# Weighting the experts' rows where they are stored, instead of where they are mixed

## The chip, the cores and the metric

The kernel runs on one core of one Trainium2 chip. The metric is the device time of one execution in microseconds (us), from the chip, not from a simulator. Engines are named as in the profile: PE (TensorE), DVE (VectorE), ACT (ScalarE), POOL (GpSimd) and SP (SyncE, which here only issues DMAs).

## What is computed

The program is a decoder of two layers on 4096 tokens of 256 numbers (16 sequences of 256). The change lies in the first layer's feed-forward part, a mixture of 8 experts with the best 2 for each token, and in the sum of its result into `x` at the start of the part that follows it:

```python
logits = xt @ gate_w.T                                   # 4096 x 8
probs = softmax(logits)
top_w, top_i = top_k(probs, 2)
top_w = top_w / (top_w.sum(axis=-1, keepdims=True) + 1e-09)
h = gelu(einsum('td,ndh->tnh', xt, w1) + b1)             # hidden 1024
out_all = einsum('tnh,nhd->tnd', h, w2) + b2
sel = take_along_axis(out_all, top_i[:, :, None], axis=1)
out = (sel * top_w[:, :, None]).sum(axis=1)
x = x + out
x = x + time_and_channel_mix(layernorm(x))               # the next part
```

## The kernel before

`X` holds all 4096 tokens in SBUF (128 partitions, 32 tiles of 256 numbers) from start to end. The parts run one after the other, each with its own semaphores: `decay_attention`, `causal_attention`, `experts_ffn`, `time_channel_mix`, `biased_attention`, `float8_ffn`. Within a part each engine has one instruction stream written out in order, and semaphores join the streams.

`experts_ffn` first normalises each token, stores the normalised tokens to HBM (`moe_tokens`) and computes the gate's logits. DVE then picks the two experts of each token and gives each of the 8192 (token, choice) pairs a place in a list in which each expert's rows stand together, padded to 71 blocks of 128 rows. To turn that list round (which token stands at a place?) it builds one-hot matrices for 8 tiles at a time (`at_row`, `at_blk`, the latter multiplied by the token's number less 2048), and PE sums their products into one PSUM area, `p_y[:, 0:71]` (line 1794). One DVE instruction (line 2009) adds 2048 and writes the row numbers `source_i`. At the same time the weights `wt` (partition, choice, tile) come from the softmax terms (lines 2012 to 2019), after the first group's rows have been copied.

The experts then run over 43 groups: 28 of two blocks, 15 of one. For group j:

- POOL gathers the group's rows of `moe_tokens` by indirect DMA, one for each block (`gx`, line 1718), up to 4 groups ahead (`RING` = 4). SP loads the expert's two matrices of 1 MB each, up to 4 groups ahead.
- PE transposes the rows (`p_t`, line 1815), multiplies with w1 (`p_h`, line 1828; four steps, the last two of which wait for ACT to have emptied a bank), transposes the rows of group j+1, then waits for `gy_ready` of group j-1, since there is one output bank `p_y`, and multiplies with w2 (line 1838; each pair of its matmuls waits for its Gelu).
- ACT applies Gelu (line 1886). In group j, after its first Gelu step, it waits for `gy_ready` of group j-1 and issues the store of that group's rows to `moe_rows_out` (line 1875).
- DVE copies the transposed rows of group j+1 (line 2006), waits for `y_ready` and adds the bias b2 on the way from PSUM to `gy` (line 2031).

`time_channel_mix` runs 16 turns of 256 tokens. POOL gathers each token's two rows from `moe_rows_out` into `got` (four indirect DMAs a turn, line 2223, three turns ahead), and DVE's `combine` multiplies each by its weight and adds it to `X`:

```python
for k in range(2):
    for t in range(TB):
        last = dve.scalar_tensor_tensor(tile_of(X, n, t), got[:, s, k, t, :], wt[:, k, bass.ds(TB * n + t, 1)],
                                        tile_of(X, n, t), ALU.mult, ALU.add)
        chain.done(last)
    chain.wait()
```

After it DVE measures the sums (`measure_x`), from which POOL, ACT and PE prepare the turn after next.

Of the kernel before, what the change touches and what calls it, by code (L numbers as in the profile page):

```python
# [5 lines left out]
F32 = mybir.dt.float32  # L6
# [1510 lines left out]
def experts_ffn(nc, ins, X, place_i, wt, rows_out, kv_all, sh):  # L1517
# [3 lines left out]

    tokens = nc.dram_tensor("moe_tokens", (B * S, D), F32, kind="Internal").ap()
    with Phase(nc, "moe") as ph:
        ident, minus_half = sh.ident, sh.minus_half[:, 0, :]
# [44 lines left out]
        owner_i = ph.sb("owner_i", [P, NG], I32)  # L1569
        place = ph.sb("place", [P, 2, NT])  # L1570
        blk = ph.sb("blk", [P, 2, NT])
        row = ph.sb("row", [P, 2, NT])
# [21 lines left out]
        names = ("warm_set wkv_in kv_proj kv_read set_up measured var_eps rstd_ready normed turned_x xT_ready logits lg_read "  # L1594
                 "gap_ready exp_ready both_ready counted owned hot hot_read source_ready gT_turned gT_ready hidden gelu_ready y_ready gy_ready "
                 "chain_v chain_p stood_p").split()
        s_ = {n: ph.sem(n) for n in names}
        stored_x = [ph.sem(f"stored_x{i}") for i in range(2)]
        fed = [ph.sem(f"loaded_w{i}") for i in range(RING)]
        drawn = [ph.sem(f"loaded_gx{i}") for i in range(RING)]  # L1600
        kept = [ph.sem(f"kept{i}") for i in range(2)]
        cx_in = [ph.sem(f"cx_in{i}") for i in range(4)]
# [17 lines left out]
        def first_row(j):  # L1620

            return 2 * P * j if tiles(j) == 2 else P * (j + NPAIR)

        def earlier(j, n):
# [51 lines left out]
        def _(pool):  # L1676
# [25 lines left out]
            chain.done(pool.tensor_copy(ramp_h[:, :], ramp[:, :]))  # L1702
            chain.wait()
            chain.done(pool.tensor_copy(token_h[:, :], token[:, :]))
            chain.wait()
# [5 lines left out]
            for i in range(2):  # L1711
                pool.wait_ge(stored_x[i], 16 * B // 2)
            for j in range(NG):
                if j >= RING:
                    pool.wait_ge(s_["gT_turned"], j - RING + 1)
                for t in range(tiles(j)):
                    n = first_row(j) // P + t
                    pool.indirect_dma_start(gx[:, j % RING, t, :], None, tokens,  # L1718
                                            bass.IndirectOffsetOnAxis(ap=source_i[:, n:n + 1], axis=0)).then_inc(drawn[j % RING], 16)
            pool.drain()  # L1720
            for i in range(2):
# [3 lines left out]
        def _(pe):  # L1725
# [65 lines left out]
            for g in range(2 * NT // 8):  # L1791
                pe.wait_ge(s_["hot"], g + 1)
                for n in range(8):
                    last = pe.matmul(p_y[:, 0:NBLK], at_row[:, g % 4, n, :], at_blk[:, g % 4, n, :],
                                     start=(g == 0 and n == 0), stop=(8 * g + n == 2 * NT - 1))
                last.then_inc(s_["hot_read"], 1)
                if g < 7:
                    project_context(9 + g)
            for u in range(16, EARLY):
                project_context(u)  # L1800
            pe.wait_ge(s_["source_ready"], 1)

            def drawn_by(j, r, i):

                if tiles(j) == 2:
                    return 32 * i + 32
                return 32 * ((NPAIR - 1 - r) // RING + 1) + 16 * ((j - NPAIR) // RING + 1)

# [35 lines left out]
        def _(act):  # L1844
# [33 lines left out]
            for j, r, i in groups(act):  # L1878
                width = tiles(j) * P
                e = expert_of(act, j)  # L1880
                for n in range(HC // 2):
# [7 lines left out]
                    if n == 0 and earlier(j, 1):  # L1889
                        store(j - 1, (r - 1) % RING)  # L1890
            store(NG - 1, (NG - 1) % RING)

        @block.vector
        def _(dve):
# [113 lines left out]
            dve.wait_ge(s_["hot_read"], 2 * NT // 8)  # L2008
            dve.tensor_scalar(source_i[:, :], p_y[:, 0:NBLK], float(MID), None, ALU.add).then_inc(s_["source_ready"], 1)
            read_rows(0, 0)  # L2010
# [7 lines left out]
            for k in range(2):  # L2018
                chain.done(dve.tensor_tensor(wt[:, k, :], wt[:, k, :], wsum[:, :], ALU.mult))
            chain.done(dve.tensor_copy(place_i[:, :, :], place[:, :, :]))  # L2020
            chain.close()

            for j, r, i in groups(dve):
                e = expert_of(dve, j)
                if not isinstance(j, int) or j < NG - 1:
                    read_rows(j + 1, (r + 1) % RING)
                dve.wait_ge(s_["y_ready"], j + 1)
                if earlier(j, 2):
                    dve.wait_ge(kept[r % 2], 16 * (RING // 2 * i + r // 2))
                for t in range(tiles(j)):  # L2030
                    last = dve.tensor_tensor(gy[:, r % 2, t, :], p_y[:, t * D:(t + 1) * D], b2[:, bass.ds(e, 1), :].rearrange("p a d -> p (a d)"), ALU.add)  # L2031
                last.then_inc(s_["gy_ready"], 1)
# [12 lines left out]
def time_channel_mix(nc, ins, X, place_i, wt, rows_out, kv_all, sh):  # L2045
# [5 lines left out]
    with Phase(nc, "mix") as ph:  # L2051
# [471 lines left out]
        def _(dve):  # L2523
# [14 lines left out]
            def combine(n, s, h):  # L2538

                dve.wait_ge(fetched[s], 64 * h + 64)  # L2540
                for k in range(2):
                    for t in range(TB):
                        last = dve.scalar_tensor_tensor(tile_of(X, n, t), got[:, s, k, t, :], wt[:, k, bass.ds(TB * n + t, 1)],
                                                        tile_of(X, n, t), ALU.mult, ALU.add)
                        chain.done(last)
                    chain.wait()
# [376 lines left out]
```

## Time and profile before

| | |
|---|---|
| Time, median of 3 runs | 1962.32 us (1961.99 to 1964.51) |
| The profiled execution's own time | 1964.35 us |
| Its span, first to last instruction | 1962.2 us |
| Busy share: PE, DVE, ACT, POOL | 87%, 62%, 57%, 31% |
| Mean granted clock of TensorE | 0.956 |
| `experts_ffn`, about | 417 to 1021 us |
| its groups, about | 508 to 1020 us |
| `time_channel_mix`, from about | 1022 us |

The span of the profiled execution is the distance from its first to its last instruction; what its own time has beside that, 2.15 us, lies around it. Positions below are in us from the start of the span. Busy time is the time in which an engine's instructions ran, so a share of 100% over a stretch means that the engine had no gap in it.

### The profile page before, as it was taken

How to read it: one execution, taken by the hardware profiler on the slowest of the kernel's cores; microseconds unless marked ns; L12 is line 12 of the kernel's file. 1: busy time of each engine (PE TensorE's matmuls, PEld its weight loads, DVE VectorE, ACT ScalarE, POOL GpSimd, SP SyncE). 2: the span in 40 equal slices, each digit the busy share in tenths (PEclk: the TensorE clock that was granted, in tenths of full speed). 3: DMA queues.
4: the chain of work that ended last, by engine and by line, in shares of the span. 5: the costliest groups of instructions: out<-in, count | busy, mean ns of one | idle time of the engine just before them, and what ended most of it. 6: DMA issues, size and time to landing. Idle time of an engine off the chain costs nothing. (4 is left out here: it accounts for less than half of the span.)

```text
span 1962.2 us, 40701 instructions
## 1 busy us (share of the span) xinstructions
PE 1700.4 (87%) x13407; PEld 1390.9 (71%) x13412; DVE 1223.2 (62%) x4212; ACT 1116.5 (57%) x2552; POOL 616.6 (31%) x783
## 2 busy tenths in 40 slices
PE   6677777779999999999988999999995999999963
PEld 5455555557788888889976877777774777777742
DVE  6689999957311111110107899899964988888756
ACT  2289999932222222222326666566643888888855
POOL 3333232321211111100114666666632122222217
PEclk9889999979999999999999999999997999999985
DMA  3100100025855565647955000000002111111002
GB/s 118 47 26 18 26 24 20 2 76 186 265 184 192 172 199 164 205 160 236 324 173 172 22 22 22 19 15 22 22 1 66 41 34 34 34 34 34 2 1 86
DMA packets 111695, 171.96 MB, mean 88 GB/s; under 512 B 6832, under 2 KB 86576, under 8 KB 110864
## 3 DMA queue, kind: packets, MB, share of 16 engines
q1 hardware_dynamic: 95248, 142.55, 22.1%
q0 software_dynamic: 6480, 17.70, 3.1%
q10 hardware_dynamic: 9776, 9.31, 1.4%
q8 instruction: 101, 1.65, 0.4%
q14 instruction: 90, 0.74, 0.1%
HBM read 143.45 MB, written 26.08 MB: 86 GB/s over the span
## 5 line engine op out<-in xcount | busy, mean ns | idle before, releaser
L1886 ACT ACTIVATE moe_hT<-moe_p_h,lane_a 128x256 f32<-128x256 f32 (+1 forms) x344 | 131.5, 434 | 370.8 <-PE moe_p_h L1828 370.8
L1828 PE MATMUL moe_p_h<-moe_gT,moe_w 128*128 128x256 f32 (+1 forms) x1376 | 255.7, 344 | 0.8 <-issue 0.8
L1838 PE MATMUL moe_p_y<-moe_w,moe_hT 128*128 128x256 f32 x1136 | 252.3, 379 | 0.0
L1828 PEld LDWEIGHTS moe_p_h<-moe_gT,moe_w 128*128 128x128 f32 x1376 | 227.3, 192 | 25.4 <-issue 1.0
L1336 ACT ACTIVATE xb_pr<-xb_sc,xb_nmax 128x256 f32<-128x256 f32 x512 | 221.1, 501 | 38.8 <-DVE xb_nmax L1393 38.7
L1838 PEld LDWEIGHTS moe_p_y<-moe_w,moe_hT 128*128 128x128 f32 x1136 | 212.5, 190 | 27.1
L1393 DVE CUSTOM_DVE_ANT_0 xb_sc<-xb_p_s,xb_neg 128x256 f32<-128x256 f32 x512 | 187.1, 419 | 54.1 <-PE xb_p_s L1202 52.6
L837 ACT ACTIVATE xa_pr<-xa_sc,xa_nmax 128x256 f32<-128x256 f32 (+1 forms) x512 | 204.1, 453 | 17.5 <-DVE xa_nmax L917 17.1
L1718 POOL DMA_INDIRECT moe_gx<-moe_tokens,moe_source_i x71 | 67.5, 951 | 456.0 <-PE moe_p_t L1815 400.1
L2031 DVE TENSOR_TENSOR moe_gy<-moe_p_y,lane_a 128x256 f32<-128x256 f32 x71 | 27.5, 421 | 229.0 <-PE moe_p_y L1838 229.0
L2006 DVE COPY moe_gT<-moe_p_t 128x512 f32<-128x512 f32 (+1 forms) x43 | 25.7, 599 | 231.9 <-PE moe_p_t L1815 231.9
L1214 PE MATMUL xb_p_p<-ident,xb_pr 128*128 128x128 f32 x1024 | 144.6, 279 | 25.4 <-DVE xb_prT L1402 17.8
L917 DVE CUSTOM_DVE_ANT_0 xa_sc<-xa_p_s,xa_neg 128x256 f32<-128x256 f32 (+1 forms) x512 | 151.6, 352 | 10.7 <-PE xa_p_s L669 9.2
L1214 PEld LDWEIGHTS xb_p_p<-ident,xb_pr 128*128 128x128 f32 x1024 | 111.8, 141 | 53.1 <-ACT xb_pr L1336 27.6
L681 PE MATMUL xa_p_p<-ident,xa_pr 128*128 128x128 f32 x768 | 118.6, 283 | 20.9 <-DVE xa_prT L926 14.9
L2311 PE MATMUL mix_p_kv<-mix_fv,mix_hid_sq 128*128 128x256 f32 x512 | 115.7, 379 | 1.7 <-ACT mix_hid_sq L2520 1.7
L681 PEld LDWEIGHTS xa_p_p<-ident,xa_pr 128*128 128x128 f32 x768 | 84.5, 144 | 44.9 <-ACT xa_pr L837 24.2
L2388 PE MATMUL mix_p_h<-mix_mixed,mix_fk 128*128 128x256 f32 x512 | 113.6, 380 | 0.0
L2388 PEld LDWEIGHTS mix_p_h<-mix_mixed,mix_fk 128*128 128x128 f32 x512 | 97.8, 191 | 13.5
L2311 PEld LDWEIGHTS mix_p_kv<-mix_fv,mix_hid_sq 128*128 128x128 f32 x512 | 96.0, 190 | 14.5 <-ACT mix_hid_sq L2520 2.1
L1402 DVE COPY xb_prT<-xb_p_p 128x512 f32<-128x512 f32 x128 | 87.7, 685 | 1.7 <-PE xb_p_p L1214 1.6
L1318 ACT ACTIVATE xb_prT<-xb_p_p 128x512 f32<-128x512 f32 x128 | 74.9, 585 | 15.8 <-PE xb_p_p L1214 15.8
(343 smaller groups left out, 3436.0 us busy)
## 6 DMA issues: line engine op xcount, KB each, us to landing
moe_w<-in_L_ffn_w_dram SPq DMA_DIRECT2D x86, 1024.0 KB
moe_rows_out<-moe_gy ACTq DMA_DIRECT2D x28, 256.0 KB
xb_kv<-moe_w SPq DMA_DIRECT2D x18, 256.0 KB, 2.1
X<-in_x_dram SPq DMA_DIRECT2D x4, 1024.0 KB, 9.8
xa_ctx<-in_ctx_turned_dram SPq DMA_DIRECT2D x16, 256.0 KB, 3.1
moe_tokens<-moe_XN_s SPq DMA_DIRECT2D x16, 256.0 KB, 2.2
xb_k_in<-xb_kv SPq DMA_DIRECT2D x16, 256.0 KB
xb_v_in<-xb_kv SPq DMA_DIRECT2D x16, 256.0 KB
```

Source lines behind the costliest of these rows:

```text
L681: last = pe.transpose(p_p[m % 2][:, (e * TB + kt) * P:(e * TB + kt + 1) * P], pr[:, m % RB, e, kt * P:(kt + 1) * P], ident[:, :])
L837: last = act.activation(pr[:, n % RB, e, 0:width], sc[:, n % RB, e, 0:width], ACT.Exp, bias=nmax[:, n % RB, e:e + 1], scale=-1.0)
L917: last = dve.tensor_tensor_reduce(out=sc[:, n % RB, e, 0:keys(t)], in0=scored_in(n, e), in1=neg[:, s, t, 0:keys(t)], scale=1.0, scalar=3e3 ...
L1214: last = pe.transpose(p_p[m % 2][:, (e * TB + kt) * P:(e * TB + kt + 1) * P], pr[:, m % RB, e, kt * P:(kt + 1) * P], ident[:, :])
L1336: last = act.activation(pr[:, n % RB, e, :], sc[:, n % RB, e, :], ACT.Exp, bias=nmax[:, n % RB, e:e + 1], scale=-1.0)
L1393: last = dve.tensor_tensor_reduce(out=sc[:, n % RB, e, :], in0=scored_in(n, e), in1=neg[:, s, t, :], scale=1.0, scalar=3e38, op0=ALU.add, ...
L1402: dve.tensor_copy(*turned_unit(m)).then_inc(s_["p_copied_v"], 1)
L1828: last = pe.matmul(p_h[n % 3][:, k * width:(k + 1) * width], w1[:, r, ic, (2 * n + k) * P:(2 * n + k + 1) * P], gT[:, r % 2, ic, 0:width], ...
L1838: last = pe.matmul(p_y[:, t * D:(t + 1) * D], hT[:, hc, t * P:(t + 1) * P], w2[:, r, hc, :], start=(hc == 0), stop=(hc == HC - 1))
L1886: last = act.activation(hT[:, 2 * n + k, 0:width], p_h[n % 3][:, k * width:(k + 1) * width], ACT.Gelu, bias=b1[:, bass.ds(e * HC + 2 * n + ...
L2311: last = pe.matmul(p_kv[:, t * D:(t + 1) * D], hid_sq[:, hc, t * P:(t + 1) * P], fv[:, hc, :], start=(hc == 0), stop=(hc == HC - 1))
L2388: last = pe.matmul(p_h[m % 2][:, k * S:(k + 1) * S], fk[:, ic, (2 * m + k) * P:(2 * m + k + 1) * P], mixed2[:, 0, ic, :], start=(ic == 0), ...
```

## The change

Each expert's output row is multiplied by its weight before it is stored, so that the mixing stage only adds. For that the weight must stand beside the row in the list's order. `weights`, a new tensor in HBM with one number for each token and choice, is filled by one DMA from `wt`, and POOL gathers from it one number for each row of a block, with indirect DMAs beside those of the rows. To know which of a token's two choices stands at a place, the one-hot products of the two choices now go to two PSUM areas; the token code has no zero (codes from 0 up are raised by one), so that a zero says "not this choice".

```diff
+    weights = nc.dram_tensor("moe_weights", (2 * B * S, 1), F32, kind="Internal").ap()
...
+        weighed = [ph.sem(f"loaded_gw{i}") for i in range(RING)]
...
 pool (set-up)
+            chain.done(pool.tensor_scalar(token_up[:, :], token[:, :], 0.0, None, ALU.is_ge))
+            chain.wait()
+            chain.done(pool.tensor_tensor(token[:, :], token[:, :], token_up[:, :], ALU.add))
+            chain.wait()
...
 pool (groups)
+            def draw_weights(j):
+                if j >= RING:
+                    pool.wait_ge(s_["gy_ready"], j - RING + 1)
+                for t in range(tiles(j)):
+                    n = first_row(j) // P + t
+                    pool.indirect_dma_start(weight[:, j % RING, t:t + 1], None, weights,
+                                            bass.IndirectOffsetOnAxis(ap=weight_i[:, n:n + 1], axis=0)).then_inc(weighed[j % RING], 16)
             for j in range(NG):
                 (gather the rows of group j)
+                if j == RING - 1:
+                    pool.wait_ge(s_["places_ready"], 1)
+                    pool.wait_ge(s_["loaded_back"], 16)
+                    for i in range(RING):
+                        draw_weights(i)
+                elif j >= RING:
+                    draw_weights(j)
...
 tensor
-                    last = pe.matmul(p_y[:, 0:NBLK], at_row[:, g % 4, n, :], at_blk[:, g % 4, n, :],
-                                     start=(g == 0 and n == 0), stop=(8 * g + n == 2 * NT - 1))
+                    k, at = divmod(8 * g + n, NT)
+                    last = pe.matmul(p_y[:, k * NBLK:(k + 1) * NBLK], at_row[:, g % 4, n, :], at_blk[:, g % 4, n, :],
+                                     start=(at == 0), stop=(at == NT - 1))
...
 scalar (after the four Gelu steps of group 0)
+                if isinstance(j, int) and j == 0:
+                    act.wait_ge(s_["weights_ready"], 1)
+                    with nc.allow_non_contiguous_dma(reason="one weight per token and choice"):
+                        act.dma_start(weights.rearrange("(k t p) a -> p (k t a)", k=2, p=P), wt[:, :, :].rearrange("p k t -> p (k t)")).then_inc(s_["loaded_back"], 16)
...
 vector
-            dve.tensor_scalar(source_i[:, :], p_y[:, 0:NBLK], float(MID), None, ALU.add).then_inc(s_["source_ready"], 1)
+            step(dve.tensor_copy(codes[:, :, :], p_y[:, 0:2 * NBLK].rearrange("p (k n) -> p k n", k=2)))
+            step(dve.tensor_tensor(code[:, :], codes[:, 0, :], codes[:, 1, :], ALU.add))
+            step(dve.tensor_scalar(code_up[:, :], code[:, :], 0.0, -1.0, ALU.is_gt, ALU.mult))
+            step(dve.scalar_tensor_tensor(source[:, :], code[:, :], float(MID), code_up[:, :], ALU.add, ALU.add))
+            dve.tensor_copy(source_i[:, :], source[:, :]).then_inc(s_["source_ready"], 1)
+            step(dve.tensor_scalar(code_up[:, :], codes[:, 1, :], 0.0, float(B * S), ALU.not_equal, ALU.mult))
+            dve.tensor_tensor(weight_i[:, :], source[:, :], code_up[:, :], ALU.add).then_inc(s_["places_ready"], 1)
             read_rows(0, 0)
...
             (after wt and place_i)
+            dve.sem_inc(s_["weights_ready"], 1)
...
                 (in each group, after read_rows(j + 1))
+                dve.wait_ge(weighed[r], drawn_by(j, r, i))
+                for t in range(tiles(j)):
+                    last = dve.tensor_scalar(b2_w[:, r % 2, t, :], b2[:, bass.ds(e, 1), :]..., weight[:, r, t:t + 1], None, ALU.mult)
+                last.then_inc(s_["bias_ready"], 1)
+                dve.wait_ge(s_["bias_ready"], j + 1)
                 dve.wait_ge(s_["y_ready"], j + 1)
...
-                    last = dve.tensor_tensor(gy[:, r % 2, t, :], p_y[:, t * D:(t + 1) * D], b2[:, bass.ds(e, 1), :]..., ALU.add)
+                    last = dve.scalar_tensor_tensor(gy[:, r % 2, t, :], p_y[:, t * D:(t + 1) * D], weight[:, r, t:t + 1], b2_w[:, r % 2, t, :], ALU.mult, ALU.add)
...
 time_channel_mix, vector, combine
                 for k in range(2):
-                    for t in range(TB):
-                        last = dve.scalar_tensor_tensor(tile_of(X, n, t), got[:, s, k, t, :], wt[...], tile_of(X, n, t), ALU.mult, ALU.add)
-                        chain.done(last)
+                    chain.done(dve.tensor_tensor(X[:, bass.ds(TB * n, TB), :], X[:, bass.ds(TB * n, TB), :], got[:, s, k, :, :], ALU.add))
                     chain.wait()
```

In `wt` a partition's 64 weights stand next to each other (256 bytes). In `weights` the number of choice k, tile t, partition p stands at 4096 k + 128 t + p, so two neighbours in a partition land 512 bytes apart.

## Rows read from the trace of the kernel before

**Rows 1.** The page, DMA queues: packets, MB, share of 16 engines' span.
```profile
q1 hardware_dynamic: 95248, 142.55, 22.1%
...
q10 hardware_dynamic: 9776, 9.31, 1.4%
```

**Rows 2.** Windows: stretch, length, busy PE, PEld, DVE, ACT, POOL; PEclk, DMA share, GB/s.
```profile
510.00:515.00 5.00, 5.00 (x17) 4.08 (x17) 1.67 (x8) 2.12 (x3) 3.78 (x5) 0.66 0.77 231
520.00:530.00 10.00, 10.00 (x48) 8.81 (x47) 0.76 (x2) 1.58 (x5) 1.17 (x2) 1.00 0.87 290
530.00:540.00 10.00, 10.00 (x50) 8.80 (x49) 0.69 (x1) 2.03 (x5) 1.89 (x2) 1.00 0.60 205
1100.00:1400.00 300.00, 275.52 (x1284) 234.05 (x1283) 274.85 (x485) 189.04 (x358) 188.88 (x182) 0.99 0.07 20
```

**Rows 3.** Timeline from `source_i` to group 0: start, length, instruction, idle before and releaser.
```profile
502.89 0.23 DVE L2009 TENSOR_SCALAR moe_source_i<-moe_p_y 128x71 uint32<-128x71 f32 x1 [0.55 <-PE moe_p_y L1794]
...
504.94 0.95 POOL L1718 DMA_INDIRECT moe_gx<-moe_tokens,moe_source_i  x1 [0.30 <-issue]
...
508.29 0.63 PE L1815 MATMUL moe_p_t<-ident,moe_gx 128*128 128x128 f32 x4 [1.90 <-DMA moe_gx<-moe_tokens,moe_source_i]
...
509.75 8.83 PE L1828 MATMUL moe_p_h<-moe_gT,moe_w 128*128 128x256 f32 x32 [0.83 <-issue]
...
510.62 0.19 DVE L2015 TENSOR_TENSOR moe_wsum<-wt 128x32 f32<-128x32 f32 x1
510.84 0.18 DVE L2016 TENSOR_SCALAR moe_wsum<-moe_wsum 128x32 f32<-128x32 f32 x1
```

**Rows 4.** Timeline of groups 0 and 1.
```profile
517.95 2.30 ACT L1886 ACTIVATE moe_hT<-moe_p_h,lane_a 128x256 f32<-128x256 f32 x6 [3.14 <-PE moe_p_h L1828]
...
525.76 7.07 PE L1828 MATMUL moe_p_h<-moe_gT,moe_w 128*128 128x256 f32 x32
526.07 0.76 DVE L2031 TENSOR_TENSOR moe_gy<-moe_p_y,lane_a 128x256 f32<-128x256 f32 x2 [6.33 <-PE moe_p_y L1838]
...
529.51 0.84 ACT L1886 ACTIVATE moe_hT<-moe_p_h,lane_a 128x256 f32<-128x256 f32 x2 [0.87 <-PE moe_p_h L1828]
...
533.10 7.07 PE L1838 MATMUL moe_p_y<-moe_w,moe_hT 128*128 128x256 f32 x32
```

**Rows 5.** DMA queues in 1019.3 to 1022.5 us: the last store alone.
```profile
q10 hardware_dynamic: 144, 0.13, 12.0%
```

**Rows 6.** DMA in 1007.20 to 1007.26 us: small packets alone.
```profile
DMA packets 3, 0.00 MB, mean 0 GB/s; under 512 B 3, under 2 KB 3, under 8 KB 3
...
q10 hardware_dynamic: 3, 0.00, 2.8%
```

**Rows 7.** The page, DMA issues: count, KB each, us to landing.
```profile
xb_kv<-moe_w SPq DMA_DIRECT2D x18, 256.0 KB, 2.1
```

**Rows 8.** Timeline of the expert part's first stage, where POOL sets up.
```profile
429.67 0.73 DVE L91 TENSOR_SCALAR moe_XN_s<-X,moe_aggr,moe_rstd 128x256 f32<-128x256 f32 x2 [0.66 <-POOL moe_rstd L85]
...
432.60 1.06 PE L1734 MATMUL moe_p_t<-ident,moe_XN_s 128*128 128x128 f32 x4
```

**Rows 9.** DVE's groups, 1100 to 1400 us: busy, mean ns; idle before, releaser.
```profile
L2543 DVE SCALAR_TENSOR_TENSOR X<-mix_got,wt,X 128x256 f32<-128x256 f32 x44 | 28.5, 688 | 7.4 <-DMA mix_got<-moe_rows_out,mix_which 7.0
```

**Rows 10.** Timeline of the mixing stage, DVE.
```profile
1045.12 1.79 DVE L2543 SCALAR_TENSOR_TENSOR X<-mix_got,wt,X 128x256 f32<-128x256 f32 x4
...
1151.83 0.69 DVE L2664 TENSOR_TENSOR mix_dif<-mix_xc 128x512 f32<-128x512 f32 x1 [0.16 <-ACT mix_xc L2497]
...
1152.70 1.67 DVE L2535 SCALAR_TENSOR_TENSOR mix_mixed<-mix_dif,lane_b,mix_xc 128x256 f32<-128x256 f32 x4 [0.17 <-DVE mix_dif L2664]
...
1165.98 0.69 DVE L2624 TENSOR_TENSOR mix_mixed_out<-mix_gated,mix_inv 128x512 f32<-128x512 f32 x1
...
1172.46 2.90 DVE L2543 SCALAR_TENSOR_TENSOR X<-mix_got,wt,X 128x256 f32<-128x256 f32 x4 [1.21 <-DMA mix_got<-moe_rows_out,mix_which]
...
1198.26 2.84 DVE L2543 SCALAR_TENSOR_TENSOR X<-mix_got,wt,X 128x256 f32<-128x256 f32 x4 [0.48 <-DMA mix_got<-moe_rows_out,mix_which]
```

More of the change, by code:

```diff
@@ L1570, in experts_ffn @@
         place = ph.sb("place", [P, 2, NT])
+        token_up = ph.sb("token_up", [P, NT])
+        codes = ph.sb("codes", [P, 2, NBLK])
+        code = ph.sb("code", [P, NBLK])
+        code_up = ph.sb("code_up", [P, NBLK])
+        source = ph.sb("source", [P, NBLK])
+        weight_i = ph.sb("weight_i", [P, NBLK], U32)
+        weight = ph.sb("weight", [P, RING, 2])
+        b2_w = ph.sb("b2_w", [P, 2, 2, D])
         blk = ph.sb("blk", [P, 2, NT])
@@ L1594, in experts_ffn @@
         names = ("warm_set wkv_in kv_proj kv_read set_up measured var_eps rstd_ready normed turned_x xT_ready logits lg_read "
-                 "gap_ready exp_ready both_ready counted owned hot hot_read source_ready gT_turned gT_ready hidden gelu_ready y_ready gy_ready "
+                 "places_ready weights_ready loaded_back bias_ready gap_ready exp_ready both_ready counted owned hot hot_read source_ready gT_turned gT_ready hidden gelu_ready y_ready gy_ready "
                  "chain_v chain_p stood_p").split()
@@ L1622, in first_row, with drawn_by @@
             return 2 * P * j if tiles(j) == 2 else P * (j + NPAIR)
+        def drawn_by(j, r, i):
+            if tiles(j) == 2:
+                return 32 * i + 32
+            return 32 * ((NPAIR - 1 - r) // RING + 1) + 16 * ((j - NPAIR) // RING + 1)
         def earlier(j, n):
@@ L1801, in _ @@
             pe.wait_ge(s_["source_ready"], 1)
[L1803 to L1807, printed above, removed]
             def turn_rows(j, r, i):
@@ L2020, in _ @@
             chain.done(dve.tensor_copy(place_i[:, :, :], place[:, :, :]))
+            chain.wait()
+            dve.sem_inc(s_["weights_ready"], 1)
             chain.close()
@@ L2026, in _ @@
                     read_rows(j + 1, (r + 1) % RING)
+                dve.wait_ge(weighed[r], drawn_by(j, r, i))
+                for t in range(tiles(j)):
+                    last = dve.tensor_scalar(b2_w[:, r % 2, t, :], b2[:, bass.ds(e, 1), :].rearrange("p a d -> p (a d)"), weight[:, r, t:t + 1], None, ALU.mult)
+                last.then_inc(s_["bias_ready"], 1)
+                dve.wait_ge(s_["bias_ready"], j + 1)
                 dve.wait_ge(s_["y_ready"], j + 1)
@@ L2030, in _ @@
                 for t in range(tiles(j)):
-                    last = dve.tensor_tensor(gy[:, r % 2, t, :], p_y[:, t * D:(t + 1) * D], b2[:, bass.ds(e, 1), :].rearrange("p a d -> p (a d)"), ALU.add)
+                    last = dve.scalar_tensor_tensor(gy[:, r % 2, t, :], p_y[:, t * D:(t + 1) * D], weight[:, r, t:t + 1], b2_w[:, r % 2, t, :], ALU.mult, ALU.add)
                 last.then_inc(s_["gy_ready"], 1)
@@ L2541, in combine @@
                 for k in range(2):
-                    for t in range(TB):
-                        last = dve.scalar_tensor_tensor(tile_of(X, n, t), got[:, s, k, t, :], wt[:, k, bass.ds(TB * n + t, 1)],
-                                                        tile_of(X, n, t), ALU.mult, ALU.add)
-                        chain.done(last)
+                    chain.done(dve.tensor_tensor(X[:, bass.ds(TB * n, TB), :], X[:, bass.ds(TB * n, TB), :], got[:, s, k, :, :], ALU.add))
                     chain.wait()
```

## The prediction

> **What bounds the kernel now.** I read four views: the windows, to see which engine has no gap in each stage; the timeline where the groups start, to see what group 0 and group 1 wait for; the DMA queues in small windows, for the cost of a packet; and the mixing stage's DVE groups, waits and timeline. In the groups PE has no gap at all: 10.00 of 10 us in both stretches, and DVE and POOL have under 2 us of work in each [rows 2]. Whatever is added to DVE or POOL there costs nothing unless PE comes to wait for it. In the mixing stage DVE is busy 274.85 of 300 us and PE 275.52 [rows 2]. What DVE waits for there by name is almost only the gathered rows: 7.0 us, right ahead of the instruction that the change replaces [rows 9].
>
> **What it removes: the weighting in `combine`.** Four multiply-adds of 128x256 with one semaphore wait between them take 1.79 us when nothing disturbs them [rows 10]. The new form is two additions of 128x512, 0.69 us each, with a wait of 0.17 between: 1.55 [rows 10]. So 0.24 us less a turn. In most turns the four take 2.84 to 2.90, 1.05 us more, while POOL's own work runs; both forms read two SBUF operands, so I leave those 1.05 in. Over the 300 us the mean is 688 ns each, 2.75 a turn [rows 9]; were the clash to vanish with the change, the gain would be 2.75 - 1.55 = 1.20 a turn. How much of 0.24 reaches the end? If DVE set the pace alone, 16 x 0.24 = 3.8 us. But the gathered rows are late too: `mixed_out` ends at 1166.67, and through PE, ACT and POOL the fetch lands for the addition at 1198.26, 31.6 us on, in a turn of 25.8 (1172.46 to 1198.26) [rows 10]. DVE is busy from the addition at 1172.46 through to its next `mixed_out`, some 20 us. The loop addition, `mixed_out`, fetch, addition is thus two turns long and holds one addition, so 0.12 a turn arrives. I take **-2.2 us** (14 turns at 0.12 and the first two in full), with ends 0 (the fetch's chain takes it all) and -19 (16 x 1.20).
>
> **What it adds ahead of the groups.** `source_i` was one DVE instruction of 0.23 us; PE's turn waits for the rows gathered from it, idle 1.90 us at 508.29 [rows 3]. Now it is five in a chain: the copy of 142 columns at some 0.3, then four at the step of small dependent instructions, 0.22 (510.62 to 510.84) [rows 3]: 0.3 + 4 x 0.22 = 1.18, so **+0.95 us**, all on the path (ends 0.8 and 1.3). The two further ones, 0.44 us, fall in the time in which DVE waits for the gather. POOL's two set-up instructions, some 0.7 us, delay the root that DVE waits for at 429.67; PE takes that tile at 432.60, 2.2 us after DVE ends [rows 8]: 0, and if that cover were gone 0.7. PE's one-hot products are as many and as wide as before: 0. Eight more semaphores to clear: taken as 0, at most 0.5.
>
> **What it adds in the groups.** 71 small gathers at 0.95 us and 0.30 between are 1.25 x 2 = 2.5 us of POOL in the 14.1 us of PE's two sets of products for a pair (7.07 twice) [rows 3, 4]; they wait for the output of four groups back, so from group 4 on they are three groups early. DVE's two bias products (0.73, as L91's pair [rows 8]) lie before `y_ready`, where DVE waits 6.33 us [rows 4]; the multiply-add in place of the addition is some 0.05 longer, and PE asks for it only 6.3 us later (526.83 to 533.10). All 0 while PE multiplies with w1 in between.
>
> **The table of weights: what is late in group 0.** The store of `wt` is issued by ACT after group 0's last Gelu, at 520.25 [rows 4]. Call T its time from issue to landing. Only then does POOL draw group 0's two blocks (2.2 us), the second landing 2.4 us after its issue ends (505.89 to 508.29 [rows 3]). DVE forms the bias (0.73, and 0.1 for a wait) and the rows (0.9). So `gy` of group 0 is ready at 520.25 + T + 6.35 = 526.6 + T, where it was ready at 526.83. Behind DVE's wait stand only this `gy` and the copy of group 2's rows, behind POOL's the draws up to group 3 and the rows of group 4, all wanted later. PE needs it at 533.10 [rows 4]: 6.5 us of cover. ACT stands at the same semaphore, to issue the store of group 0, so the Gelus of 529.51 and later start only then; with the issue and one Gelu step of 0.84, less what PE does meanwhile with the first step's result, I count 0.7 us more. The stall is T - 5.8.
>
> What is T? Nothing like it is in the trace. The destination's neighbours are 512 bytes apart, so each of 8192 numbers is a run of its own, 512 for each of 16 DMA engines. That runs become packets the page shows: 28 stores of 256 rows and 15 of 128 are 9088 rows, and with 16 closing packets for each of 43 stores 9776 [rows 1]. The cost of a packet I bound by two rows. The last store took 12.0% of 16 x 3.2 us for 144 packets, 43 ns each, at 1 KB [rows 5]. Three packets under 512 bytes took 2.8% of 16 x 0.06 us: 9 ns each, but those are a transfer's closing marks [rows 6]. Both far from a 4-byte write to HBM; I take the middle, 26 ns: 13.3 us, and 2.1 for the fixed part (a 256 KB store lands in 2.1 [rows 7]). The engines are also loading experts: 0.87 busy in 520 to 530 and 0.60 after [rows 2], some 12.3 us of work up to 536, in packets of 73 ns (22.1% of 16 x 1962.2 over 95248 [rows 1]). If the small packets take turns with those, up to all of that work comes ahead; I add half, 6. T = 21.5, **stall +15.7 us**. The ends: 512 x 9 + 2.1 = 6.7 (stall 0.9) and 512 x 43 + 2.1 + 12.3 = 36.4 (stall 30.6). If T is under 5.8 the stall is nothing.
>
> The Trainium skill speaks against this store ("DMA: Bandwidth & Descriptors", Rules for kernel authors): a strided last dimension lowers to one descriptor per element. Its page "VectorE: DVE Perf Modes", The three transpose paths, puts a plain DMA that transposes by strides at 19 times the crossbar's, of which it gives 1309 ns for 128x128. By that, an estimate from the page: 24.9 us for 16384 elements, 12.4 for these 8192, a stall of 6.6 and a sum of some 1969. No row here shows an element-wise transfer.
>
> **The clock after the stall.** After the gap before 508.29 the first 32 products took 8.83 us where later ones take 7.07, at a granted clock of 0.66 over 510 to 515 [rows 2, 3, 4]. That is partly time at 1.2 in place of 2.4 GHz. A stall of over 10 us should bring that again: **+1.8 us** (0 to 3.5).
>
> **Sum.** -2.2 + 0.95 + 15.7 + 1.8 = +16.25. The profiled execution's 1964.35 (span 1962.2 and 2.15 around it) goes to 1980.6; it lies 2.03 above the median of 1962.32, and against the median the forecast is **1978.6 us**.
>
> **Rivals.**
> A, the table is there in time: packets at 9 to 14 ns, no turns taken, T under 9.2. Sum against the median 1962.3 - 2.2 + 0.95 + 0.9 to 5.2 (the stall, with the clock's 1.8 at the upper end) = 1962.0 to 1966.2, so no measurable loss; it ends on the other side. For it: the 9 ns of [rows 6] and 4 bytes are little beside 1 KB. Against: each needs its own read and write and goes to HBM. It decides at T = 9.2, where the loss is 3.9 us. Chance 0.15.
> B, the addition in the mixing stage stops clashing with POOL and DVE alone sets the pace: -19 in place of -2.2, 1961.8. For it: 1.05 us of each 2.9 is clash [rows 10]. Against: two operands in SBUF as before, and the fetch loop. Chance 0.05, with a short table store in it some times, then faster by up to 15.
> C, the table takes longer still: the store's packets are made one after another, or each waits for a whole expert's packet; at 73 + 43 ns a packet T = 61.5, stall 55.7, sum 2018.6. For it: 87% busy engines at the issue [rows 2]. Against: that load ends when PE stalls, as the next is asked for by `y_ready`. Chance 0.08.
> My forecast has the remaining 0.72.
>
> **How the numbers follow.** The forecast's own ends: the sum with T = 9.2 and 36.4, 1966 to 1993.5. To leave out no more than 2 in 10 the range takes in most of A: 1962 to 1994. About 0.2% (3.9 us) is what a measurement can tell from no change. Faster: part of B and the lowest of A, 0.05. Same: most of A, part of B, 0.15. Slower: the forecast, C and the rest of B, 0.80.
>
> **What the profile after would show.** One wait of PE of 8 to 30 us ahead of line 1838's counterpart in group 1, and no other gap up to the end of the groups; queue q10 with 8192 + 16 packets more, nearly all under 512 bytes, between about 521 and 543; PE's idle before 508.29 grown from 1.90 to some 2.85; the two additions at 1.55 us undisturbed and 2.5 disturbed; the mixing turns shorter by 0.1 to 0.3 us. I am wrong if PE has no gap in group 1 (then A), if the packet count does not grow by one for each number, if the granted clock does not fall after the stall, or if the time moves in a stage that I priced at 0, such as the single-block groups, where POOL and the DMA engines have least room.

## The result and the profile after

The changed kernel takes **1987.33 us** (median of 4 runs, 1980.84 to 1990.12) against 1962.15 (1961.95 to 1964.51, 4 runs) for the kernel before on the same chip: a ratio of 1.0113, 95% interval 1.0098 to 1.0129. It is 25 us slower. The forecast was 1978.6, the range 1962 to 1994. The profiled execution took 1990.12, its span 1988.3, with a mean granted clock of 0.952 (0.956 before).

The page's busy times and queues, where q1 and q10 answer to [rows 1]:

```profile
PE 1702.3 (86%) x13412; PEld 1391.5 (70%) x13412; DVE 1243.8 (63%) x4257; ACT 1116.1 (56%) x2552; POOL 685.4 (34%) x856
...
q1 hardware_dynamic: 95248, 142.55, 22.0%
q10 hardware_dynamic: 17984, 9.34, 2.9%
...
moe_w<-in_L_ffn_w_dram SPq DMA_DIRECT2D x86, 1024.0 KB, 8.6
```

The last line is for the expert loads: 86 of 1 MB, 8.6 us from issue to landing in the median. The bytes are nearly the same, but q10 has 17984 - 9776 = 8208 packets more: one for each of 8192 numbers, and 16 closing ones.

The timeline of groups 0 and 1, which answers to [rows 3, 4] (start, length, instruction; in brackets the idle time before it and what ended it):

```profile
502.94 0.20 DVE L2049 CAST moe_source_i<-moe_source 128x71 uint32<-128x71 f32 x1
...
507.93 1.09 PE L1847 MATMUL moe_p_t<-ident,moe_gx 128*128 128x128 f32 x4 [2.60 <-DMA moe_gx<-moe_tokens,moe_source_i]
...
509.85 9.46 PE L1860 MATMUL moe_p_h<-moe_gT,moe_w 128*128 128x256 f32 x32 [0.83 <-issue]
...
519.58 0.40 ACTq L1926 DMA_DIRECT2D moe_weights<-wt  x1
...
526.49 7.07 PE L1860 MATMUL moe_p_h<-moe_gT,moe_w 128*128 128x256 f32 x32
527.48 0.38 SPq L1671 DMA_DIRECT2D moe_w<-in_L_ffn_w_dram  x1
527.96 0.41 SPq L1672 DMA_DIRECT2D moe_w<-in_L_ffn_w_dram  x1
...
533.39 0.60 PE L1847 MATMUL moe_p_t<-ident,moe_gx 128*128 128x128 f32 x4
...
552.85 0.94 POOL L1740 DMA_INDIRECT moe_weight<-moe_weights,moe_weight_i  x1 [39.43 <-DMA moe_weights<-wt]
...
557.21 0.88 DVE L2080 SCALAR_TENSOR_TENSOR moe_gy<-moe_p_y,moe_weight,moe_b_w 128x256 f32<-128x256 f32 x2
...
558.14 9.22 PE L1870 MATMUL moe_p_y<-moe_w,moe_hT 128*128 128x256 f32 x32 [24.15 <-DVE moe_gy L2080]
```

Read it from below. PE stood 24.15 us ahead of group 1's products with w2 and was released by DVE's `gy`. `gy` had waited for the first draw of weights. That draw had stood on POOL for the table's store, issued at 519.58. By name, PE waits for DVE; the cause is a DMA three links back. The page's group of those products says that this happens once and never again in 43 groups (idle before them in total, and the part of the releaser):

```profile
L1870 PE MATMUL moe_p_y<-moe_w,moe_hT 128*128 128x256 f32 x1136 | 254.5, 381 | 24.1 <-DVE moe_gy L2080 24.1
```

The queues while the store was under way (519.5 to 553 us; the issues give KB each and us to landing):

```profile
DMA packets 10516, 3.38 MB, mean 101 GB/s; under 512 B 8264, under 2 KB 10176, under 8 KB 10516
...
q10 hardware_dynamic: 8208, 0.03, 93.7%
q1 hardware_dynamic: 2308, 3.35, 50.4%
...
moe_w<-in_L_ffn_w_dram SPq DMA_DIRECT2D x2, 1024.0 KB, 25.2
moe_weights<-wt ACTq DMA_DIRECT2D x1, 32.0 KB, 32.5
```

And four of them inside it, 528 to 532 us, when the two expert loads of 527.48 and 527.96 had been issued:

```profile
DMA packets 1220, 0.00 MB, mean 1 GB/s; under 512 B 1220, under 2 KB 1220, under 8 KB 1220
...
q10 hardware_dynamic: 1220, 0.00, 202.4%
```

In these 4 us not one packet of q1 ended, and in the next 4 two did, beside 1492 of q10. The packets of 4 bytes moved 1 GB/s meanwhile, and the two loads took 24.1 and 26.3 us to land in place of the median of 8.6. (A share above 100% I take to be packets of one engine that overlap in the record.)

How the store's own 8208 packets spread over its time (packets of q10 that ended in each stretch): none from 519.5 to 522, 3365 from 522 to 525, 4502 from 525 to 540, 247 from 540 to 545 and 94 from 545 to 553.

The mixing stage, which answers to [rows 9, 10]: DVE's group over 1120 to 1420 us (busy, mean ns; idle before), then two turns of the timeline.

```profile
L2591 DVE TENSOR_TENSOR X<-X,mix_got 128x512 f32<-128x512 f32 x24 | 25.3, 1054 | 7.5 <-DMA mix_got<-moe_rows_out,mix_which 7.0
```
```profile
1058.10 1.42 DVE L2591 TENSOR_TENSOR X<-X,mix_got 128x512 f32<-128x512 f32 x2 [6.56 <-DMA mix_got<-moe_rows_out,mix_which]
...
1199.94 2.52 DVE L2591 TENSOR_TENSOR X<-X,mix_got 128x512 f32<-128x512 f32 x2 [0.94 <-DMA mix_got<-moe_rows_out,mix_which]
...
1225.90 1.42 DVE L2591 TENSOR_TENSOR X<-X,mix_got 128x512 f32<-128x512 f32 x2 [0.51 <-DMA mix_got<-moe_rows_out,mix_which]
```

Where the span's 26.1 us lie, from stage lengths in the two timelines (the second to the fourth line lie within the fifth):

| stretch | before | after | difference |
|---|---|---|---|
| up to group 0's first product | 509.75 | 509.85 | +0.1 |
| group 0's first 32 products | 8.83 | 9.46 | +0.6 |
| PE's gap in group 1 | none | 24.15 | +24.15 |
| the 32 products behind it | 7.07 | 9.22 | +2.15 |
| groups in all (first product to last `gy`) | 509.4 | 536.5 | +27.1 |
| mixing stage (first `mix_which` to last `scale_z`) | 433.3 | 430.6 | -2.7 |
| behind it, up to the end | 506.3 | 507.9 | +1.6 |

The last line is of parts that the change does not touch, and stages vary by as much between executions (experiments 4 and 8).

### The profile page after: what moved, and what is told of

Same layout as the page of the kernel before. It is cut to its first block and busy times, and to the rows that moved or that the text cites. A ratio compares the mean times of both kernels' runs of the same rounds, so it can differ in the third digit from the quotient of the medians.

```text
span 1988.3 us, 40844 instructions
## 1 busy us (share of the span) xinstructions
PE 1702.3 (86%) x13412; PEld 1391.5 (70%) x13412; DVE 1243.8 (63%) x4257; ACT 1116.1 (56%) x2552; POOL 685.4 (34%) x856
## 3 DMA queue, kind: packets, MB, share of 16 engines
q10 hardware_dynamic: 17984, 9.34, 2.9%
## 5 line engine op out<-in xcount | busy, mean ns | idle before, releaser
L1870 PE MATMUL moe_p_y<-moe_w,moe_hT 128*128 128x256 f32 x1136 | 254.5, 381 | 24.1 <-DVE moe_gy L2080 24.1
L1740 POOL DMA_INDIRECT moe_weight<-moe_weights,moe_weight_i x71 | 66.9, 943 | 360.1 <-DVE moe_gy L2080 298.4
L2080 DVE SCALAR_TENSOR_TENSOR moe_gy<-moe_p_y,moe_weight,moe_b_w 128x256 f32<-128x256 f32 x71 | 31.8, 480 | 204.1 <-issue 129.0
```

The lines of the kernel that those rows point to most:

```text
L1870: last = pe.matmul(p_y[:, t * D:(t + 1) * D], hT[:, hc, t * P:(t + 1) * P], w2[:, r, hc, :], start=(hc == 0), stop=(hc == HC - 1))
```

## The experiments

The theory after the result: the whole loss is the table's store, which lands 33 us after its issue, and most of that is the price of 8192 separate 4-byte writes. Rivals: the store is short and only kept waiting by the expert loads beside it; or the loss has a second source in the new draws, the bias products or the longer chain; or the mixing stage, too, has lost what it should have won.

**1. `quiet_stores`: the store by itself.** The kernel before, with five stores of `wt` in the mixing stage, where the DMA engines are 7% busy [rows 2]. SP waits for each before it issues the next.

```diff
+sp.dma_start(scratch[0].rearrange("(n p) a -> p (n a)", p=P), flat_wt).then_inc(tried, 16)
+sp.wait_ge(tried, 16)
+sp.dma_start(scratch[1].rearrange("(n p q) a -> p n (q a)", p=P, q=16)[:, :, 0], flat_wt).then_inc(tried, 16)
...
+sp.dma_start(scratch[2].rearrange("(p n q) a -> p n (q a)", p=P, q=2)[:, :, 0], flat_wt).then_inc(tried, 16)
...
+sp.dma_start(scratch[3].rearrange("(p n) a -> p (n a)", p=P), flat_wt).then_inc(tried, 16)
...
+sp.dma_start(scratch[4].rearrange("(n p) a -> p (n a)", p=P), flat_wt).then_inc(tried, 16)
```

> The kernel before, with five stores of the 8192 weights to tensors that nobody reads, issued by SP one after another (each waits for the one before) in the mixing stage, where the DMA engines are 0.07 busy: (1) the change's own order, neighbours 512 bytes apart, partitions 4 bytes apart; (2) the same order with every number in a 64-byte line of its own; (3) every partition's numbers in a region of its own, 8 bytes apart; (4) every partition's 64 numbers together, 256 bytes; (5) the first again. If the packets cost so much by themselves (my theory now, 512 a DMA engine at some 60 ns): (1), (2), (3) and (5) all 25 to 33 us, (4) about 2 us. If most of the 32.5 us came from taking turns with the experts' loads: (1) and (5) 7 to 15 us. If what costs is that 16 partitions write into one 64-byte line: (1) and (5) near 30, (2) and (3) 15 or less.

SP's waits in that stretch (total, times, longest us; a wait stands at the line behind its store, so L2166 is the first store's, L130 the fifth's):

```profile
SPq L2170 <- DMA tried<-wt: 42.4, 1, 42.4
SPq L2166 <- DMA tried<-wt: 26.3, 1, 26.3
SPq L130 <- DMA tried<-wt: 25.8, 1, 25.8
SPq L2168 <- DMA tried<-wt: 17.4, 1, 17.4
SPq L2172 <- DMA tried<-wt: 1.1, 1, 1.1
```

With hardly anything beside it, the change's own order takes 26 us, twice. No expected pattern came out whole: with one price for every write the first three would be alike, and if only lines of 64 bytes that 16 partitions share were dear, the third would take 15 or less. The bytes are not the price: the same 32 KB with each partition's 64 numbers in one run take 1.1. Nor is the number of packets alone: 8192 in each of the first three layouts, and 26.3, 17.4 (a 64-byte line for each number) and 42.4 (each partition writes its own region, 8 bytes apart). The stores also held up the mixing stage's row gathers, landing up to 33.7 us after their issue in place of some 3, and the kernel took 2013.83 us (one run) against 1963.24, 50 us more.

**2. `row_table`: the change, with its table contiguous.** Each partition's 64 numbers are one run of 256 bytes, and DVE works out the other index with three more small operations.

```diff
-act.dma_start(weights.rearrange("(k t p) a -> p (k t a)", k=2, p=P), wt[:, :, :].rearrange("p k t -> p (k t)"))
+act.dma_start(weights.rearrange("(p n) a -> p (n a)", p=P), wt[:, :, :].rearrange("p k t -> p (k t)"))
...
-step(dve.tensor_scalar(code_up[:, :], codes[:, 1, :], 0.0, float(B * S), ALU.not_equal, ALU.mult))
-dve.tensor_tensor(weight_i[:, :], source[:, :], code_up[:, :], ALU.add)
+step(dve.tensor_scalar(code_up[:, :], codes[:, 1, :], 0.0, float(NT), ALU.not_equal, ALU.mult))
+step(dve.tensor_scalar(code[:, :], source[:, :], 1.0 / P, -0.498, ALU.mult, ALU.add))
+step(dve.tensor_scalar(code[:, :], code[:, :], ROUND, -ROUND, ALU.add, ALU.add))
+step(dve.scalar_tensor_tensor(code[:, :], code[:, :], -float(2 * NT * P - 1), code_up[:, :], ALU.mult, ALU.add))
+dve.scalar_tensor_tensor(weight_i[:, :], source[:, :], float(2 * NT), code[:, :], ALU.mult, ALU.add)
```

> The change with the table kept as wt has it, number n of partition p at 64 p + n: one packet of 256 bytes a partition, three more small DVE instructions for the places. If the whole loss is the wait for the table's store: PE has no gap in group 1, and the time is before + 1.1 (source_i's chain) - 2.9 (mixing) = about 1960.3, ratio to before 0.998 to 1.000. If the small gathers, POOL or the bias products cost anything in the 43 groups, it stays 3 us or more above before (over 1965). If the two additions gain nothing, 1963.

```profile
522.22 0.35 ACTq L1925 DMA_DIRECT2D moe_weights<-wt  x1
...
527.61 0.94 POOL L1740 DMA_INDIRECT moe_weight<-moe_weights,moe_weight_i  x1 [10.84 <-DMA moe_weights<-wt]
...
532.00 0.88 DVE L2082 SCALAR_TENSOR_TENSOR moe_gy<-moe_p_y,moe_weight,moe_b_w 128x256 f32<-128x256 f32 x2
...
536.47 7.07 PE L1870 MATMUL moe_p_y<-moe_w,moe_hT 128*128 128x256 f32 x32
```

1964.17 us (12 runs) against 1963.24 (23), ratio 1.0001 (0.999 to 1.0012). The table lands in 4.7 us, `gy` is ready at 532.9, 3.6 us before PE's products, which have no idle time before them; the groups take 509.3 us, as before the change (509.4). The draws, the bias products and the multiply-adds are all still there. So the store's layout is the whole of the 25 us to within some 2, and everything else that the change adds in the groups costs nothing. It does not beat the kernel before, and the 1960.3 that was expected lies just below the interval (from 1961.3).

**3. `adds_only`: the mixing part alone.** `combine` gets the two additions and nothing else changes, so the weights are left out of the sum.

```diff
-for t in range(TB):
-    last = dve.scalar_tensor_tensor(tile_of(X, n, t), got[:, s, k, t, :], wt[:, k, bass.ds(TB * n + t, 1)],
-                                    tile_of(X, n, t), ALU.mult, ALU.add)
-    chain.done(last)
+chain.done(dve.tensor_tensor(X[:, bass.ds(TB * n, TB), :], X[:, bass.ds(TB * n, TB), :], got[:, s, k, :, :], ALU.add))
```

> The kernel before with only the mixing stage's two additions in place of the four multiply-adds; it leaves the weights out of the sum. My theory (one addition in a loop of two turns): 2 to 3 us less than before, ratio about 0.9987. DVE alone sets the pace: 3.8 to 4.5 us less. The fetch takes it all: within 1 us of before. The clash with POOL vanishes: 15 us or more less.

1960.89 us (12 runs) against 1963.24: ratio 0.9988 (0.9976 to 1.0001), -2.4 us with an interval from -4.7 to +0.2. The rest of the change only adds work, so this is about the most that it can win here, and it does not stand out of the measurement. DVE's group over 1120 to 1420 us:

```profile
L2542 DVE TENSOR_TENSOR X<-X,mix_got 128x512 f32<-128x512 f32 x24 | 27.3, 1137 | 9.0 <-DMA mix_got<-moe_rows_out,mix_which 8.6
```

The same two additions have a mean of 1137 ns here and 1054 in the changed kernel.

**4. `early_store`: the same store some 7 us earlier.** ACT issues it ahead of its loop over the groups, in place of behind group 0's last Gelu.

```diff
+act.wait_ge(s_["weights_ready"], 1)
+act.dma_start(weights.rearrange("(k t p) a -> p (k t a)", k=2, p=P), wt[:, :, :].rearrange("p k t -> p (k t)")).then_inc(s_["loaded_back"], 16)
 for j, r, i in groups(act):
...
-    if isinstance(j, int) and j == 0:
-        act.wait_ge(s_["weights_ready"], 1)
```

> The change with the same strided store issued by ACT ahead of group 0's Gelus, at about 512 in place of 519.6. If its length is its own (32.5 us): it lands at 545, the stall is 24.1 - 7.5 = 17 us, and the time is 7 to 8 us less than the changed kernel's 1987, about 1980. If its length comes from taking turns with the experts' loads, which are heaviest from 500 to 523, it lands little earlier than before: stall 22 or more, 1985 or more.

```profile
517.18 0.41 ACTq L1912 DMA_DIRECT2D moe_weights<-wt  x1
...
551.19 0.94 POOL L1740 DMA_INDIRECT moe_weight<-moe_weights,moe_weight_i  x1 [32.48 <-DMA moe_weights<-wt]
...
556.48 8.85 PE L1870 MATMUL moe_p_y<-moe_w,moe_hT 128*128 128x256 f32 x32 [18.17 <-DVE moe_gy L2080]
```

1984.98 us (4 runs), ratio 1.0108 (1.0087 to 1.0128). Issued 2.4 us after group 0's first product in place of 9.7, the store still took 33.3 to land (32.5 in the changed kernel). PE's gap is 6.0 us shorter and the groups 7.1 (529.4 to 536.5): the start moves, the length stays. The median shows only some 2 us of it, where 7 to 8 were expected. The stretch ahead of `source_i`, in which these kernels hardly differ, ends up to 7 us apart between executions (500.9 to 508.2), enough to hide the rest; four runs do not show more.

**5. `own_rows`: the order that was slowest by itself.** Each partition has a region of its own, the two choices of a token side by side, stored by two DMAs.

```diff
+for k in range(2):
+    act.dma_start(weights.rearrange("(p t k) a -> p t (k a)", p=P, k=2)[:, :, k], wt[:, k, :]).then_inc(s_["loaded_back"], 16)
```

> The change with as many packets (8192 of 4 bytes) but another order in HBM: number (k, t) of partition p at 64 p + 2 t + k, so every partition writes its own 256 bytes, in two DMAs (one for each choice). In the mixing stage such an order took 42 us where the change's own order took 26. If the loss is the landing of the table less its cover, whatever makes it long: T about 33 + 16 = 49 us, PE's gap in group 1 about 24 + 16 = 40, the time 14 to 18 us above the changed kernel's, about 2003. If in its place the store's length is set by the experts' loads and the number of packets, not by the addresses: as the changed kernel, 1987.

```profile
569.26 0.94 POOL L1740 DMA_INDIRECT moe_weight<-moe_weights,moe_weight_i  x1 [55.81 <-DMA moe_weights<-wt]
...
574.45 9.71 PE L1870 MATMUL moe_p_y<-moe_w,moe_hT 128*128 128x256 f32 x32 [40.31 <-DVE moe_gy L2084]
```

2008.17 us (4 runs) against 1963.05: ratio 1.0228 (1.0203 to 1.0252), +45 us. The draws start 49.5 us after the first issue (519.72 to 569.26), 16.3 later than in the changed kernel; by themselves the two layouts lay 16.1 apart (42.4 and 26.3). With as many numbers stored at the same point of the program, the destination's order moves the end by 20 us; that the store is two DMAs here is not what makes it long, as the one of experiment 1 took 42.4.

**6. `extra_add`: how much DVE work per turn reaches the end.** The kernel before, with one more addition of 128x512 into a spare tile in each turn of the mixing stage.

```diff
+chain.done(dve.tensor_tensor(spare[:, :, :], got[:, s, 0, :, :], got[:, s, 1, :, :], ALU.add))
+chain.wait()
```

> The kernel before with one more addition of 128x512 in each turn's combine, right ahead of the multiply-adds, its result used by nobody. Undisturbed it is 0.7 us with its wait. If DVE alone sets the mixing stage's pace: 16 x 0.7 = 11 us more, or more than that where it clashes with POOL. If the loop of two turns with one addition in it sets it (my theory): half, 5 to 7 us more. If the fetch's chain hides it: within 2 us of before.

DVE's group over 1120 to 1420 us:

```profile
L2546 DVE SCALAR_TENSOR_TENSOR X<-mix_got,wt,X 128x256 f32<-128x256 f32 x48 | 33.6, 741 | 0.9
```

1970.92 us (7 runs) against 1963.05: ratio 1.0042 (1.003 to 1.0055), +7.9 us. A turn has one more addition of 0.69, and four multiply-adds of 741 ns where [rows 9] have 688 (more of its turns have the clash): 0.9 us in all. In full that is 14.4 over 16 turns, by half 7.2. The interval is 5.9 to 10.8 us: the full price is out, and the half, from the loop of two turns, fits.

**7. `quiet_more`: the store's length by count and by distance.** As experiment 1, with 2048, 4096 and 8192 numbers in the change's order, the 8192 read back, and 8192 stored 512 bytes apart.

```diff
+sp.dma_start(scratch[0].rearrange("(n p) a -> p (n a)", p=P), wt[:, 0, 0:16]).then_inc(tried, 16)
...
+sp.dma_start(back[:, :], scratch[2].rearrange("(n p) a -> p (n a)", p=P)).then_inc(tried, 16)
...
+sp.dma_start(scratch[3].rearrange("(n p q) a -> p n (q a)", p=P, q=128)[:, :, 0], flat_wt).then_inc(tried, 16)
```

> The kernel before with five transfers in the mixing stage, one after another: (1) 2048 numbers in the change's order, (2) 4096, (3) 8192, (4) those 8192 read back from HBM into SBUF in the same order, (5) 8192 written with each number 512 bytes from any other. If each packet costs the same: (1) 8, (2) 14, (3) 26 us. If the length comes from a queue that fills (the first 3365 packets in the changed kernel went in 3 us): (1) 3 to 5 us and steeper later. (4) tells whether reading costs as much: 26 if the packet itself is the price, under 10 if it is the write. (5) as the 64-byte lines, 17, if only shared lines matter; less if neighbouring lines matter too.

SP's waits, again at the line behind each transfer (L2167, L2169 and L2171 are the three counts, L2173 the reading, L130 the 512 bytes):

```profile
SPq L2171 <- DMA tried<-wt: 23.4, 1, 23.4
SPq L2169 <- DMA tried<-wt: 13.8, 1, 13.8
SPq L130 <- DMA tried<-wt: 12.1, 1, 12.1
SPq L2167 <- DMA tried<-wt: 11.1, 1, 11.1
SPq L2173 <- DMA mix_back<-tried: 5.9, 1, 5.9
```

Reading the same scattered numbers, again 8208 packets, takes a quarter of the time of writing them (5.9 against 23.4), so the making of the descriptors isn't the price. Nor is the SBUF side, which all the stores share: spread 512 bytes apart, the same 8192 writes take half (12.1). Most of it is the write to HBM. A quarter and a half of the numbers take 11.1 and 13.8 us, so the length doesn't go with the count. Neither of the two expected series (8, 14 and 26, or 3 to 5 and steeper later) came out. One thing more the trace shows. The first two lines are the packets of 1137 to 1140 us, the last the issue of the 2048 numbers at 1137.18 (KB, us to landing):

```profile
DMA packets 2064, 0.01 MB, mean 3 GB/s; under 512 B 2064, under 2 KB 2064, under 8 KB 2064
...
q1 hardware_dynamic: 2064, 0.01, 30.8%
...
tried<-wt SPq DMA_DIRECT2D x1, 8.0 KB, 11.4
```

All 2048 packets and the 16 closing ones are over by 1140, and the transfer lands at 1148.6. So more than 8 of its 11.4 us lie behind its last packet on record, and no packet's length in the trace holds that time. What the writes wait for then, no run shows.

**8. `row_table_old_mix`: the table and the new groups, with the old mixing.** `row_table` with the four multiply-adds of before in `combine`, so each weight is applied twice.

```diff
-chain.done(dve.tensor_tensor(X[:, bass.ds(TB * n, TB), :], X[:, bass.ds(TB * n, TB), :], got[:, s, k, :, :], ALU.add))
+for t in range(TB):
+    last = dve.scalar_tensor_tensor(tile_of(X, n, t), got[:, s, k, t, :], wt[:, k, bass.ds(TB * n + t, 1)],
+                                    tile_of(X, n, t), ALU.mult, ALU.add)
+    chain.done(last)
```

> The row table with the mixing stage's four multiply-adds kept, so each weight is applied twice. It holds all that the change adds and nothing of what it removes. If only source_i's chain costs: before + 1.1, ratio 1.0005, and 2 to 4 us more than the row table with the additions. If the 71 small gathers and the bias products cost in the groups: over 1.002.

1963.33 us (10 runs) against 1963.05: ratio 1.0002 (0.9991 to 1.0012). The groups take 509.3 us, so they are free without the help of the mixing stage too. Against `row_table` no difference can be measured; the mixing stage is 430.1 us there and 431.3 here. The kernel before, whose `combine` is the same as here, has 433.3, so 2 us of this stage's length come and go without any change in it.

## Why the prediction was right, and where it was off

**The mechanism held.** One wait of PE in group 1, none after it, 8208 packets more, the released chain in the predicted order (store, draw, bias, `gy`, PE), and the time inside the range. Rival A (T under 9.2) is out, as T is 33.3; it is what a contiguous table gives (experiment 2). Rival C would have needed T = 61.5, far above it, and early issue does not shorten T, as it would if waiting behind a given expert load made it (experiment 4). Rival B, the end of the clash in the mixing stage, is out: disturbed turns still show 2.52 us, and nothing near -19 came.

**The mis-sized term was T**, 21.5 predicted, 33.3 measured (519.58 to 552.85). Its parts: packets at 26 ns and the fixed part, 15.4, where the store by itself takes 23.4 to 26.3; and 6 for taking turns with the expert loads, where 33.3 - 26.3 = 7.0 is left, or 9.9 by the shorter one. So the sharing came out about right in size and the packet badly: (26.3 - 2.1) / 512 is 47 ns as a mean, and 42 by the shorter one, at the upper of the two bounds, 43, or above it. The lower bound, 9 ns, was no price of a write at all: experiment 7 has 2064 packets over within 3 us and their transfer landing 8 us later. For reading it does hold: 512 x 9 ns + 2.1 = 6.7, and the 8192 numbers came back 6.3 us after their issue. Nor was the sharing in turns: the loads stood still first (none of their packets from 528 to 532), and the store's last 94 packets fell among theirs from 545 to 553, where the prediction had the last at 543. The middle between two bounds, one from a transfer's closing marks and one from 1 KB packets, was a choice without a row near it. Had I followed the row of the upper bound, T would have been 512 x 43 ns + 2.1 + 6 = 30.1 and the forecast 1987.2 against the measured 1987.33; that agreement is partly luck, since the next term was off the other way.

**Stall from T.** Predicted T - 5.8, so 27.5 at the true T; measured 24.15, T - 9.1. `own_rows` has the same difference (49.5 - 40.3 = 9.2). Three parts: from the first draw to `gy` 5.24 us (552.85 to 558.09) in place of 6.35; the store issued 14.4 us before PE ran dry at 533.99, in place of the 12.85 between 520.25 and 533.10; and the 0.7 for the late Gelus is no part of the gap, since PE went on 0.05 us after `gy`. In `early_store` the difference is larger (34.0 - 18.2), by the earlier issue.

**The clock.** Predicted +1.8 behind the stall, measured +2.15 (9.22 against 7.07). The windows (busy PE, PEld, DVE, ACT, POOL; granted clock, DMA share, GB/s) of the stretch behind the first wait, of the gap, and of the stretch behind it:

```profile
510.00:515.00 5.00, 5.00 (x13) 4.05 (x14) 1.97 (x9) 1.28 (x1) 2.80 (x3) 0.55 0.94 306
535.00:550.00 15.00, 0.00 (x0) 0.00 (x0) 0.00 (x0) 0.00 (x0) 0.00 (x0) 0.61 1.23 82
556.00:562.00 6.00, 3.86 (x9) 3.15 (x10) 2.75 (x7) 2.29 (x6) 4.48 (x6) 0.50 0.14 44
```

At 0.50 TensorE runs at the lower of its two levels, 1.2 GHz, behind a gap in which no engine worked. Not in my sum: the first 32 products of group 0 took 0.6 us more, at a clock of 0.55 for the 0.66 of [rows 2]. The wait ahead of them was longer by 0.7, but that is not the reason: in `row_table` it was 2.97 us and they took 8.83, as before, and in `quiet_more` and `quiet_stores`, which do nothing new up to there, they took 10.12 and 7.15. So these products' time varies by itself, and the 1.8 was read from one execution. Behind the stall it was +1.8 in `early_store` (8.85) and +2.6 in `own_rows` (9.71).

**The chain to `source_i`.** Predicted 1.18 us for five instructions and +0.95; measured 1.31 from 501.83 to 503.14, +1.08. PE's idle time grew from 1.90 to 2.60, predicted 2.85. In this execution the stage ahead of it ended 1.06 us earlier, so nothing of it shows in the total.

**Groups at 0.** Right: 509.3 us with all of it in experiments 2 and 8, 509.4 without it.

**The mixing stage.** Predicted -2.2; the traces show -2.7, `adds_only` -2.4. The way there was partly off: the saving of a turn is not 0.24 us. Like turns compared, it is 1.79 - 1.42 = 0.37 undisturbed and some 0.35 disturbed (2.84 to 2.90 [rows 10] against 2.52), since the two additions with their wait take 1.42 and not 1.55. Half of 0.36 over 16 turns is 2.9. The groups' means seem to say more, 0.64 a turn (4 x 688 ns against 2 x 1054), but they mix turns with the clash and turns without, and how many have it changes between executions: the two additions have 1137 ns in `adds_only`. The prediction read its 2.75 a turn off such a mean. That -2.7 agrees with -2.2 is worth little: the stage differs by 2 us between kernels with the same `combine` (433.3 before, 431.3 in experiment 8), and none of the intervals tells the gain from nothing.

**Packets and price.** Rule and row agree on the form: the Trainium skill ("DMA: Bandwidth & Descriptors", Rules for kernel authors) has a strided last dimension lower to one descriptor for each element, and the trace has 8208 packets more. They part on the price: the estimate from "VectorE: DVE Perf Modes", The three transpose paths, also of the Trainium skill, was 12.4 us for T, and the store takes 23.4 to 26.3 by itself and 33.3 in its place; it is only with 512 bytes between the numbers that it takes about that, 12.1.

## What to carry to other kernels

Before a scattered store is put ahead of something that waits for it, count its runs and see how they lie in HBM: here the same 32 KB took 1.1 us in runs of 256 bytes and 12 to 42 us as 4-byte writes, and three small operations on an index removed the whole loss. When the engine that waits is named after an innocent instruction, follow the releasers back to the DMA, and ask of a DMA not only when it lands but what else stands still meanwhile. And weigh what an edit can win (some 2 us, as the saved work sat in a loop that a fetch also paces) against the dependency that it puts at a pipeline's start, where no earlier work covers it; and where the rows near a cost bound it widely, don't take their middle.

## What the runs showed of the hardware that I had not expected

- **Small writes hold up the other queues.** From 528 to 532 us the record has 1220 packets of q10 and none of q1, though two expert loads were under way; these took 24.1 and 26.3 us to land, where the median is 8.6. In the quiet stage, too, the stores delayed gathers on another queue to 33.7 us. I had expected turns.
- **The packets don't run at an even pace.** 3365 of them are on record in the first 3 us (522 to 525), 783 in the next 3. The price comes later than the first of them would say, and partly behind the last of them: 2048 writes are over on record within 3 us and land after 11.4.
- **The order of the addresses counts by a factor of 3.5**: 12.1 us with 512 bytes between two numbers, 17.4 with 64, 23.4 to 26.3 where 16 partitions write neighbours, 42.4 where one partition writes every 8 bytes. The Trainium skill ("DMA: Bandwidth & Descriptors", Specifications) says that below 512 bytes a transfer reads, modifies and writes; dearer writes where numbers lie close together agree with that, but no run here shows the mechanism, and it stays open.
- **The way back is cheap**: the same 8192 numbers are read from HBM in 5.9 us.
